# Weighting expert results as they leave PSUM and adding them to the output rows by accumulating scatters

### What is the reference?

```python
x = x + tanh(g_xattn[0]) * xattn(layernorm(x), ctx_512, Wq, Wkv_expand, Wout)
x = x + tanh(g_ffn[0]) * ffn(layernorm(x), Wr, Wg, Wu, Wd)

def ffn(x, Wr, Wg, Wu, Wd):          # E = 8, K = 2, D = F = 256
    probs = softmax(x @ Wr)
    topk_w, topk_idx = top_k(probs, 2)
    topk_w = topk_w / sum(topk_w)
    for i in range(8):
        w_i = sum(topk_w * (topk_idx == i))
        h = silu(x @ Wg[i]) * (x @ Wu[i])
        output = output + w_i * (h @ Wd[i])
    return output
```

### What does the change do?

The two weights of each token are sorted into the tiles with the same one-hot matrices as the indices. Each weight times 2^14 is split into three bf16 parts, and 16 matmuls of 72 columns, behind the first tile's transposes, bring them to their slots; the factor 2^14 comes with the reading of the one-hot pattern as bf16. ScalarE multiplies each result with its slot's weight as it copies it out of PSUM. The residual rows are stored to `out` before the loop. The scatter adds its rows to `out` in memory; slots without an assignment have an index out of bounds and are left out. Two tiles can name one token, so each scatter waits until the one before it has landed. `yout`, its fetch, the additions and the stores at the end are gone, and a scatter is issued with the gather six tiles on, where it was seven.

```diff
@@ -106,9 +107,9 @@
         tile_expert = sb("tile_expert", [P, J], U32)
         number = sb("number", [P, TOPK * NB * (J + 1)], F16)
         idx = sb("idx", [P, 2, J], U32)
+        w_slot = sb("w_slot", [P, J])
 
         xnd = nc.dram_tensor("xnd", (NTOK, D), F32, kind="Internal").ap()
-        yout = nc.dram_tensor("yout", (TOPK * NTOK + NTILES * P, D), F32, kind="Internal").ap()
 
         cuts = [0]
 
...
@@ -143,6 +143,8 @@
         sg = prob
         h = nrm
 
+
+        sorted_weights = ps[:, 6, D:D + W_PARTS * J]
         scr = v[:, NB // 2:NB, :, :].rearrange("p b h w -> p (b h w)")
         scr_cuts = [0]
 
...
@@ -160,13 +162,18 @@
         cum = scratch(1 + E)
         cum_start, cum_end = cum[:, 0:E], cum[:, 1:1 + E]
         past = scratch(J * E).rearrange("p (j e) -> p j e", e=E)
-        tile_e, e0 = scratch(J), scratch(J)
+        tile_e = scratch(J)
         row = scratch(J).bitcast(I32)
+        block_row = scratch(J).bitcast(I32)
+        w_left = scratch(TOPK * NB).rearrange("p (k t) -> p k t", k=TOPK)
+        w_part = scratch(W_PARTS * TOPK * NB // 2).bitcast(BF16).rearrange("p (u m) -> p u m", u=W_PARTS)
 
         vflat = v[:, 0:NB // 2, :, :].rearrange("p b h w -> p (b h w)").bitcast(F16)
         NA, NJ = TOPK * NB * P, TOPK * NB * J
         at_place = vflat[:, 0:NA].rearrange("p (q m) -> p q m", q=P)
         at_tile = vflat[:, NA:NA + NJ].rearrange("p (j m) -> p j m", j=J)
+        at_number = vflat[:, NA + NJ:NA + 2 * NJ].rearrange("p (j m) -> p j m", j=J)
+        at_weight = vflat[:, NA + 2 * NJ:NA + (2 + W_PARTS) * NJ].bitcast(BF16).rearrange("p (u j m) -> p u j m", u=W_PARTS, j=J)
 
         places = first_weights[:, :].bitcast(F16)[:, 0:NA].rearrange("p (q m) -> p q m", q=P)
         tiles = number[:, 0:NJ].rearrange("p (j m) -> p j m", j=J)
...
@@ -209,16 +215,11 @@
         at_place_set = sem("at_place_set")
         xg_in = [sem(f"xg_in{s}") for s in range(SLOTS)]
         y_sent = [sem(f"y_sent{s}") for s in range(SLOTS)]
-        ys_free = sem("ys_free")
         xgT_done, xgT_hi, xgT_lo = sem("xgT_done"), sem("xgT_hi"), sem("xgT_lo")
         gu_done, silu_done, h_done, hT_done, hT_hi, hT_lo, y_done, y_out = (
             sem(n) for n in ("gu_done", "silu_done", "h_done", "hT_done", "hT_hi", "hT_lo", "y_done", "y_out"))
-        yk_in = [sem(f"yk_in{t}") for t in range(NB)]
-
-        ON_POOL = [1, 2, 4, 5, 6]
-        add0_done, weighted = sem("add0_done"), sem("weighted")
-        add1_done, last_done = sem("add1_done"), sem("last_done")
-        out_done = sem("out_done")
+        x1_stored = sem("x1_stored")
+        at_weight_set, weights_sorted, w_slot_set = sem("at_weight_set"), sem("weights_sorted"), sem("w_slot_set")
 
         x_v = x.rearrange("(b p) d -> p b d", p=P)
         out_v = out.rearrange("(b p) d -> p b d", p=P)
...
@@ -254,7 +254,7 @@
             return n // GPB + 1 if pT_on_dve(n) else n + 1 - (n + 2) // GPB
 
-        GU_LAG, H_LAG, Y_LAG, SEND_LAG, FREE_LAG = 1, 2, 3, 7, 9
+        GU_LAG, H_LAG, Y_LAG, SEND_LAG = 1, 2, 3, 6
 
         def tile_due(j, lag):
 
...
@@ -274,22 +274,6 @@
         LAST = NB - 1
         LAST_O, LAST_BACK, LAST_ATT, LAST_OUT = [6, 0], [1, 3], [2, 6], 4
 
-
-        def all_sent(eng):
-
-
-            for j in range(NTILES - SLOTS + 1, NTILES + 1):
-                eng.wait_ge(y_sent[j % SLOTS], 16 * uses(j))
-
-        def reload(eng, t):
-            eng.dma_start(yk[:, t, :, :], yout_v[:, t, :, :]).then_inc(yk_in[t], 16)
-
-        def store_row(eng, t):
-            if t in ON_POOL:
-                eng.wait_ge(last_done, ON_POOL.index(t) + 1)
-            else:
-                eng.wait_ge(add1_done, len([u for u in range(t + 1) if u not in ON_POOL]))
-            eng.dma_start(out_v[:, t, :], xs[:, t, 0:D]).then_inc(out_done, 16)
 
         block = stack.enter_context(nc.Block())
 
...
@@ -328,6 +312,9 @@
                 sp.wait_ge(norm2, b + 1)
                 sp.dma_start(xnd_v[:, b, :], nrm[:, b % 2, :]).then_inc(xn_stored[b % 2], 16)
 
+                sp.wait_ge(x1_done, b + 1)
+                sp.dma_start(out_v[:, b, :], xs[:, b, 0:D]).then_inc(x1_stored, 16)
+
             load_expert(0)
             load_expert(1)
             sp.dma_start(cst16[:, P:], consts16[:, P:]).then_inc(in_rest, 16)
...
@@ -343,19 +330,15 @@
             for b in range(NB - 4, NB):
                 store(b)
 
-            all_sent(sp)
-            for t in range(0, NB, 2):
-                reload(sp, t)
-            for t in range(0, NB, 2):
-                store_row(sp, t)
-            sp.wait_ge(out_done, 16 * NB)
+
+            for j in range(NTILES - SLOTS + 1, NTILES + 1):
+                sp.wait_ge(y_sent[j % SLOTS], 16 * uses(j))
 
         @block.gpsimd
         def _(pool):
             nc.gpsimd.memset(mean_of[:, :], QSCALE / D).then_inc(mean_of_set, 1)
             nc.gpsimd.memset(mhalf[:, :, :], -0.5).then_inc(mhalf_set, 1)
             nc.gpsimd.memset(one[:, :], 1.0).then_inc(mhalf_set, 1)
-            nc.gpsimd.memset(unused[:, 0:1], 0.0).then_inc(ys_free, SLOTS)
             nc.gpsimd.memset(v[:, :, :, HD:HD + 1], 1.0).then_inc(pads_set, 1)
             nc.gpsimd.memset(v[:, :, :, HD + 1:VW], 0.0).then_inc(pads_set, 1)
             pool.wait_ge(mhalf_set, 2)
...
@@ -411,10 +394,6 @@
                 pool.wait_ge(xn_stored[u], 16 * NB // 2)
 
             for j in range(1, NTILES + 1 + SEND_LAG):
-                t = tile_due(j, FREE_LAG)
-                if t is not None and t <= NTILES - SLOTS:
-                    pool.wait_ge(y_sent[t % SLOTS], 16 * uses(t))
-                    nc.gpsimd.memset(unused[:, t:1 + t], 0.0).then_inc(ys_free, 1)
                 t = tile_due(j, 0)
                 if t is not None:
                     if t > SLOTS:
...
@@ -426,14 +405,14 @@
                 if t is not None:
                     if t == 1:
                         pool.wait_ge(idx_set, 2)
+                        pool.wait_ge(x1_stored, 16 * NB)
+                    else:
+
+                        pool.wait_ge(y_sent[(t - 1) % SLOTS], 16 * uses(t - 1))
                     pool.wait_ge(y_out, t)
-                    nc.gpsimd.indirect_dma_start(yout, bass.IndirectOffsetOnAxis(ap=idx[:, 1, t:t + 1], axis=0),
-                                                 ys[:, t % SLOTS, :], None).then_inc(y_sent[t % SLOTS], 16)
-
-            for i, t in enumerate(ON_POOL):
-                pool.wait_ge(add0_done, t + 1)
-                pool.wait_ge(weighted, i + 1)
-                nc.gpsimd.tensor_tensor(xs[:, t, 0:D], xs[:, t, 0:D], ys[:, t, :], ALU.add).then_inc(last_done, 1)
+                    nc.gpsimd.indirect_dma_start(out, bass.IndirectOffsetOnAxis(ap=idx[:, 1, t:t + 1], axis=0),
+                                                 ys[:, t % SLOTS, :], None, bounds_check=NTOK - 1, oob_is_err=False,
+                                                 compute_op=ALU.add).then_inc(y_sent[t % SLOTS], 16)
 
         @block.scalar
         def _(act):
...
@@ -570,26 +549,12 @@
                 t = tile_due(j, Y_LAG)
                 if t is not None:
                     act.wait_ge(y_done, t)
-                    act.wait_ge(ys_free, t)
-                    nc.scalar.copy(ys[:, t % SLOTS, :], ps[:, 6 + t % 2, 0:D]).then_inc(y_out, 1)
-
-            all_sent(act)
-            for t in range(1, NB, 2):
-                reload(act, t)
-
-            def weigh(t):
-                act.wait_ge(yk_in[t], 16)
-                nc.scalar.activation(ys[:, t, :], yk[:, t, 1, :], ACT.Copy, scale=wk[:, 1, t:t + 1]).then_inc(weighted, 1)
-
-            weigh(1)
-            weigh(2)
-            weigh(4)
-            store_row(act, 1)
-            weigh(5)
-            store_row(act, 3)
-            weigh(6)
-            store_row(act, 5)
-            store_row(act, 7)
+                    if t == 1:
+                        act.wait_ge(w_slot_set, 1)
+                    if t > SLOTS:
+                        act.wait_ge(y_sent[t % SLOTS], 16 * uses(t - SLOTS))
+                    nc.scalar.activation(ys[:, t % SLOTS, :], ps[:, 6 + t % 2, 0:D], ACT.Copy, scale=w_slot[:, t:t + 1]
+                                         ).then_inc(y_out, 1)
 
         @block.vector
         def _(dve):
...
@@ -791,7 +756,7 @@
                                         ).then_inc(at_place_set, 1)
                 if m == 0:
                     dve.wait_ge(same_tile_set, 1)
-                    nc.vector.tensor_tensor(at_tile, at_tile, numbers.unsqueeze(1).to_broadcast([P, J, M]), ALU.mult
+                    nc.vector.tensor_tensor(at_number, at_tile, numbers.unsqueeze(1).to_broadcast([P, J, M]), ALU.mult
                                             ).then_inc(tiles_set, 1)
 
             dve.wait_ge(shift_done, NB)
...
@@ -802,8 +767,9 @@
             step(nc.vector.tensor_scalar(row, ps[:, 2, 0:J], 1.0, None, ALU.subtract))
             nc.vector.tensor_scalar(idx[:, 0, :].bitcast(I32), row, TOPK * NTOK - 1, 1, ALU.bitwise_and, ALU.logical_shift_right
```

(49 more changed lines are left out.)

### What does the profiler show before the change?

How to read it: one execution, slowest core, us unless ns; L and a number is a source line. 1 busy time by engine, 2 the same in 40 slices (tenths; PEclk the granted TensorE clock), 3 DMA queues, 4 the chain that set the end, 5 groups by cost and what they waited for, 6 DMA issues and landing times.

```text
span 192.4 us, 3903 instructions
## 1 busy us (share of the span) xinstructions
PE 158.3 (82%) x1103; PEld 111.8 (58%) x1103; DVE 111.0 (58%) x477; ACT 96.3 (50%) x288; POOL 122.8 (64%) x154
## 2 busy tenths in 40 slices
PE   7399999999992999999795489999999999992000
PEld 7364666456561655565463328888888888882000
DVE  0129458889894288989868734444444444430191
ACT  3024782878645476787853414554455445551140
POOL 4001013999999999999992187477887777335071
PEclk9859999999999579999999669999999999999555
DMA  6899000360005042441001123233332243212792
GB/s 166 266 322 339 1 5 0 121 211 0 0 5 173 20 164 56 167 143 53 0 27 55 32 68 102 75 112 82 111 108 96 99 112 88 78 58 83 241 331 82
DMA packets 13348, 20.45 MB, mean 106 GB/s; under 512 B 1872, under 2 KB 8016, under 8 KB 13328
## 3 DMA queue, kind: packets, MB, share of 16 engines
q1 hardware_dynamic: 9120, 11.87, 19.0%
q0 software_dynamic: 2208, 6.03, 10.2%
q10 hardware_dynamic: 2000, 2.31, 3.4%
HBM read 15.09 MB, written 5.11 MB: 105 GB/s over the span
## 4 chain that ended last, share of the span: by engine, by line
PE 56%; POOL 15%; DVE 12%; DMA 9%; issue 3%; ACT 1%; ACTq 0%; SPq 0%; DVEq 0%; POOLq 0%
PE ps L1124 8%; PE ps L1125 8%; PE ps L1126 8%; POOL W L381 6%; PE ps L907 6%; POOL W L378 5%; PE ps L881 3%; DMA first_weights<-Wo 3%; PE ps L977 3%; DMA kb<-yout 3%; PE ps L1045 3%; PE ps L1157 3%; PE ps L1135 3%; DVE ps L648 2%; POOL first_weights L399 2%
## 5 line engine op out<-in xcount | busy, mean ns | idle before, releaser
L648 DVE CUSTOM_DVE_ANT_0 ps<-ps,cst,rstd_x 128x128 f32<-128x128 f32 x128 | 37.2, 354 | 9.7 <-PE ps L907 9.7
L508 ACT ACTIVATE prob<-ps,negm 128x128 f32<-128x128 f32 x128 | 37.0, 390 | 0.3 <-DVE negm L648 0.3
L430 POOL DMA_INDIRECT yout<-stage,idx x23 | 22.7, 986 | 13.4 <-ACT stage L574 8.4
L422 POOL DMA_INDIRECT qT<-xnd,idx x23 | 22.5, 978 | 9.0 <-DVE idx L806 4.0
L907 PE MATMUL ps<-kb,qT 32*128 32x256 f32 x128 | 23.3, 441 | 3.5 <-ACT prob L508 3.3
L381 POOL TENSOR_TENSOR W<-stage,W 128x512 fp32r<-128x512 f32 x18 | 22.9, 1271 | 1.4
L836 DVE TENSOR_TENSOR nrm<-ps,prob 128x256 f32<-128x256 f32 x23 | 9.8, 425 | 21.9 <-ACT prob L562 21.9
L977 PE MATMUL ps<-cst,prob 128*128 128x128 f32 x124 | 20.4, 289 | 0.0
L366 POOL TENSOR_TENSOR rstd_x<-mv,mhalf 128x2 f32<-128x2 f32 (+1 forms) x3 | 2.4, 814 | 27.9 <-DVE mv L606 27.9
L1124 PE MATMUL ps<-W,xgT 128*128 x46 | 20.1, 437 | 0.0
L562 ACT ACTIVATE prob<-ps 128x256 f32<-128x256 f32 x23 | 8.8, 383 | 22.5 <-PE ps L1126 22.5
(11 more groups left out here) (151 smaller groups left out, 329.1 us busy)
## 6 DMA issues: line engine op xcount, KB each, us to landing
stage<-Wgu SPq DMA_DIRECT2D x6, 512.0 KB, 3.5
stage<-Wd SPq DMA_DIRECT2D x6, 256.0 KB, 3.9
stage<-xT SPq DMA_DIRECT2D x2, 512.0 KB, 5.0
W<-Wgu SPq DMA_DIRECT2D x2, 512.0 KB, 7.2
xnd<-nrm SPq DMA_DIRECT2D x8, 128.0 KB, 1.9
kb<-yout SPq DMA_DIRECT2D x4, 256.0 KB, 5.1
kb<-yout ACTq DMA_DIRECT2D x4, 256.0 KB, 5.6
xs<-x SPq DMA_DIRECT2D x2, 256.0 KB, 5.6
```

The costliest lines, as they stand in the source:

```text
L422: nc.gpsimd.indirect_dma_start(xg[:, t % SLOTS, :], None, xnd, bass.IndirectOffsetOnAxis(ap=idx[:, 0, t:t + 1], axis=0)).then_inc(xg_in[t ...
L430: nc.gpsimd.indirect_dma_start(yout, bass.IndirectOffsetOnAxis(ap=idx[:, 1, t:t + 1], axis=0), ys[:, t % SLOTS, :], None).then_inc(y_sent[ ...
L508: op = nc.scalar.activation(prob[:, n % 2, j * P:(j + 1) * P], ps[:, n % 4, j * P:(j + 1) * P], ACT.Exp, bias=negm[:, n % 4, j:j + 1], sca ...
L648: op = nc.vector.tensor_tensor_reduce(head, head, mask, rstd_x[:, b, :], LARGEST, ALU.add, ALU.min, negm[:, n % 4, j:j + 1])
```

### How fast was the old version?

| | |
|---|---|
| median of 3 runs | 194.04 us (193.59 to 195.0) |
| profiled execution, its time and its span | 194.21 us, 192.4 us |
| busy: PE, DVE, ACT, POOL | 158.3, 111.0, 96.3, 122.8 us |
| granted clock from 125 to 165 us | 1.00 of full speed |
| PE busy from 125 to 145 us (20 us) | 20.00 us |
| PE busy from 173 to 193 us (20 us) | 1.57 us |
| POOL `yout` scatters | 23, 22.7 us busy |
| POOL `xnd` gathers | 23, 22.5 us busy |

### What was predicted before the run?

The prediction took the chain of accumulating scatters as the bound: start at 123.9, 20 x 3.5 = 70 us, and 5.4 us for empty tiles end at 199.3; with 1.6 us beyond the span, 201 us, range 182 to 222.

### Did it help?

New time over old: 1.176, so slower.

The changed kernel takes 227.94 us (median of 4 runs, 227.29 to 229.39) where the kernel before took 193.81 us in the same comparison: a ratio of 1.176, 95% interval [1.168, 1.185]. It is 34 us slower, and the forecast of 201 us (182 to 222) was too low.

The account below looks back on a forecast made before the run.

Parts of the forecast that it names:

- The bound moves to the chain of scatters: In the tile loop, each scatter waiting for the landing before gives a 3.5 us period, above TensorE's 2.55 us.
- The landing of an accumulating scatter: In the loop, reading then writing the output row makes a scatter land 3.3 us after issue, against 2.4 us plain.
- From landing to the next scatter: In the loop, the wake-up after a landing, taken as 0.2 us, on top of the 3.3 us landing.
- forecast period of 3.5 us: In the loop, scatter to scatter: 3.3 us landing plus wake-up, for about 20 tiles holding rows, 70 us.
- Empty tiles "pass in 1.8 us": At the loop's end, some three empty tiles should pass in 1.8 us each, 5.4 us.
- more than its span: After the profiled span, the measured time exceeds the span by 1.6 us, taking 199.3 us to 201 us.
- The start of the loop: Before the first tile's products, sixteen 72-column matmuls start all tiles about 1.2 us later; the similar sort took 1.31 us.
- The removed end: Behind the last scatter's landing, the change removes fetch of yout, additions and stores, 14.4 us.
- The other side: In the loop, additions land in 2.4 to 2.6 us, TensorE stays the bound: 181 us; faster by over 1% given 0.32.
- TensorE's clock: In the loop, stalls might lower TensorE's granted clock and lengthen tiles, counting against the 181 us case; no size given.

### Why the forecast had the direction and not the size

**The main cause.** The forecast was 201 us, slower than the kernel before, for the right reason but by 27 us too little. The changed kernel is 34 us slower, because the additions to shared rows force each scatter to wait until the one before has landed, and that chain of 23 scatters is slower than TensorE. A full tile takes 3.8 us from issue to landing and 0.8 us from there to the next issue, 4.6 us in all, where TensorE needs 2.55 us. With the wait alone taken out, and the same accumulating, bounds-checked scatters sent to rows of their own, the kernel took 195.56 us instead of 227.94: the wait is 32.4 us of the 34. The wait is dear because of what stands in it. Plain scatters in order took 196.06 us, with the bounds check 204.84 us, with the addition as well 227.94 us; the same plain scatters without order took 182.06 us. In the profiled spans the 33.9 us (226.3 - 192.4) add up so: the time from the first to the last scatter grew by 43.5 us (52.9 to 96.4), the first scatter went out 1.6 us later, and what lies behind the issue of the last scatter shrank by 11.2 us (16.8 to 5.6).

**The bound moves to the chain of scatters: right.** The forecast set the time from one scatter to the next, landing included, against TensorE's 2.55 us per tile. The chain of waits shows landing after landing, GpSimd idle for 36.2 us on them, and TensorE idle for 23.9 us on gathers that stand behind the scatters.

**The landing of an accumulating scatter, estimated at 3.3 us: too low, and the first term that was mis-sized.** It is 3.8 us, 1.4 us over the plain scatter's 2.4. The reasoning (the destination is read, then written) gave the direction, but there are two costs. GpSimd issues for 1.59 us instead of 0.99, and behind the issue's end the landing takes 2.2 us instead of 1.4. By the counts, the queue carries 144 packets per scatter instead of 48 ((4416 - 23 x 48) / 23). In the trace these are 128 of 1,024 bytes, one for each row, and 16 of 4 bytes, where a plain scatter has 32 of 4,096 bytes and the same 16; a full scatter's packets run from 2.1 to 3.5 us after the start of its issue instead of 1.5 to 2.1 us. Taking the addition alone away brought all of it back (1.01 us, 2.4 us, 2208 packets). The Trainium skill's page "DMA: Bandwidth & Descriptors", section "Anatomy of one DMA — SWDGE (gpsimd) path", gives 2.0 us and the bytes at 436 GB/s, an estimate of 2.3 us for these 128 KB. The plain scatter's 2.4 us agrees; the accumulating scatter of the same bytes took 3.8 us.

**From landing to the next scatter, taken as 0.2 us: the second term that was mis-sized.** It is 0.8 us. With the bounds check alone away it was 0.3 us, and the kernel 6.0 us faster (221.92 us). All three kernels with the check have a MOVE on the scatter's line, between the wait and the scatter, and none of the others has one. It lasts 0.03 us itself; what fills the rest of the step the trace does not show. Without the wait it costs nothing that shows: there 0.30 us lie before each issue, as with plain scatters. So what counted was that this work stands behind the wait. Landing and step together turn the forecast period of 3.5 us into 4.56 us on average.

**Empty tiles "pass in 1.8 us": wrong, and the third mis-sized term.** They take 3.48 us each. All slots are out of bounds, yet the issue takes 1.55 us and the landing 2.7 us, and the trace has 128 packets of 8 bytes for them. Tiles of 25 and 31 rows landed in 3.0 to 3.1 us, full ones in 3.8. There are four empty tiles, not three.

**The sum redone.** The first scatter goes out at 124.3 us (forecast 123.9), 18 periods of 4.56 us follow, four short ones of 14.3 us together, and a landing of 2.7 us: 223.4 us; the span ends at 226.3 us, and this run took 1.9 us more than its span (forecast 1.6). The forecast had 20 x 3.5 + 5.4 = 75.4 us where 82.1 + 14.3 + 2.7 = 99.1 us stand. Of the 27 us by which the forecast was low, these are 23.7: the 19 tiles with rows account for about 16 and the four empty ones for about 8. The rest is the 2.9 us between the last landing and the end of the span, for which the forecast had nothing, and 0.4 us at the start. Each 0.1 us in the period is 2 us in the end, as the forecast said, so the 21 us between 201 and the upper bound of 222 us left the period about 1 us of room; it took 1.06 us, and the empty tiles and the end came on top.

**The start of the loop, forecast 1.2 us later: about right.** The 16 matmuls for the weights took 2.38 us, nearly twice the 1.31 us of the similar sort. But from the first gather to the first result leaving PSUM are 11.97 us (110.90 to 122.87) instead of 10.99, 1.0 us more. TensorE was busy for 11.9 of the 12 us from 113 us on, where it had been for 11.1, so a part of the new matmuls went into time in which it had waited. The first scatter went out 1.6 us later: 0.35 us of that lie before the first gather, and 0.3 us between the weighted copy and the scatter.

```profile
114.45 2.38 PE L1110 MATMUL ps<-v 128*128 128x72 bf16 x16
122.87 0.47 ACT L556 ACTIVATE stage<-ps,w_slot 128x256 f32<-128x256 f32 x1 [0.28 <-PE ps L1095]
```

**The removed end, 14.4 us: 2.6 us too much. The other side, 181 us: right in the sum, in part by luck.** The 14.4 us are all that lay behind the last landing, but not all of it goes. With addition, bounds check and order all taken out, the kernel took 182.06 us, 11.7 us less than before, with TensorE busy throughout the stretch from 125 to 145 us, and 2.6 us still lay between its last landing, at 177.5 us, and the end of its span, at 180.1. The forecast for this side put that landing at 179.5 us, though its own numbers give at most 179.4 (176.8 + 2.6), and nothing behind it. The two errors, 2.0 and 2.6 us, nearly cancel.

**TensorE's clock, named as a further risk: present, but not the cause.** In the stretch from 145 to 165 us the granted clock is 0.91 with TensorE busy 12.5 of 20 us (columns: PE, PEld, DVE, ACT, POOL, granted clock, DMA share, GB/s). TensorE waited there for gathers, and the chain runs through the landings.

```profile
145.00:165.00 20.00, 12.47 (x64) 10.10 (x64) 4.95 (x13) 6.44 (x17) 10.76 (x9) 0.91 0.37 62
```

**Could the scatters have done without the order?** The Trainium skill's page "DMA: Bandwidth & Descriptors", section "Rules for kernel authors", says that an accumulating transfer reads its destination and writes it later, and that another write landing in between is lost; by that, the wait is needed wherever two tiles can name one token. No run here shows such a loss. The runs show what could be won by doing without: with rows of their own, accumulating scatters without order took 195.56 us, which is still not faster than the kernel before (193.75 us in that comparison). There GpSimd bounds the loop, with 1.59 + 0.30 + 0.99 + 0.30 = 3.18 us of issuing per tile.

### What carries over to other kernels?

Before additions are moved into memory, price the chain that they create: full landing time plus the step from the semaphore to the next issue, times the number of dependent transfers, against the period of the engine that bounds the loop. Here 11 us gained at the end, once, were traded for 2 us more per tile with rows, 18 times, and for empty tiles that cost 3.5 us each. Ask also what of the removed end stays: 2.6 us of the 14.4 did. And a wait between transfers passes every late landing on to the end: 2.70 us was the usual period of plain scatters in order without the bounds check, 2.95 us (65.0 / 22) the mean.

### What did the runs show of the hardware that was not expected?

- An accumulating scatter of 128 rows of 1 KB is issued by GpSimd in 1.59 us, a plain one in 0.99 us, and lands 3.8 us after the start of its issue instead of 2.4 us; the queue counts 144 packets instead of 48, one of 1,024 bytes for each row instead of packets of 4,096.
- An accumulating scatter whose 128 slots are all out of bounds still takes 1.55 us to issue and 2.7 us to land; a plain one under the bounds check takes 0.98 and 2.1 us.
- The bounds check adds 0.5 us between a wait and the scatter behind it, and no visible time where the queue doesn't wait there.
- Of 23 equal plain scatters in order, six took 2.61 to 4.55 us to land and the others at most 2.58 us. Each of the six had an instruction load beside it; that the loads are the cause is not shown.
